# One early batch of norm statistics, a reordered zero fill and earlier gathers in a fused four-layer kernel on one Trainium2 core

**Trace summary.** One profiled execution on the slowest core, in us unless ns is written; L12 is line 12 of the kernel. 1 busy time (PEld: TensorE's weight loads), 2 busy tenths in 40 slices (PEclk: granted clock), 3 DMA queues, 4 the chain that ended last, 5 costly groups with the idle time before them and its releaser, 6 DMA issues.

```text
span 1491.7 us, 28462 instructions
## 1 busy us (share of the span) xinstructions
PE 1285.2 (86%) x9120; PEld 1141.4 (77%) x9120; DVE 1002.6 (67%) x2076; ACT 799.3 (54%) x1543; POOL 454.3 (30%) x495
## 2 busy tenths in 40 slices
PE   5665666059999999946999999999999999999996
PEld 4453544048888888835989989999899999998996
DVE  5665667437777777763867767667677676676665
ACT  4211221236666666633657666666666666666663
POOL 1145565721111111132632425216233251251010
PEclk9886888569999999977999999999999999999998
DMA  8992122248999999851101001001000010010000
GB/s 269 418 360 89 67 75 91 90 160 288 309 294 306 297 295 298 291 171 36 44 8 33 26 15 47 5 21 42 14 28 21 14 49 0 25 39 0 8 1 8
DMA packets 58381, 173.65 MB, mean 116 GB/s; under 512 B 10064, under 2 KB 26960, under 8 KB 56144
## 3 DMA queue, kind: packets, MB, share of 16 engines
q1 hardware_dynamic: 36096, 105.44, 20.0%
q0 software_dynamic: 21504, 67.13, 14.5%
q10 hardware_dynamic: 720, 0.28, 0.1%
HBM read 86.83 MB, written 85.98 MB: 116 GB/s over the span
## 4 chain that ended last, share of the span: by engine, by line
PE 61%; DVE 11%; DMA 11%; issue 7%; ACT 4%; POOL 3%; SPq 2%; another core or an unknown queue 1%; DVEq 0%; ACTq 0%; POOLq 0%
PE bank L788 17%; DMA experts<-in_moe_in 9%; PE bank L793 8%; PE bank L838 6%; PE bank L777 6%; PE bank L823 4%; PE bank L813 4%; PE bank L879 3%; PE bank L824 2%; PE bank L814 2%; POOL y_rows L421 2%; PE bank L708 2%; DVE experts L1470 1%; DVE experts L1483 1%
## 5 line engine op out<-in xcount | busy, mean ns | idle before, releaser
L788 PE MATMUL bank<-layer_r 128*128 128x256 f32 x2048 | 309.5, 289 | 11.1 <-issue 5.1
L1274 DVE TENSOR_TENSOR layer_r<-W,layer_r 128x1024 fp32r<-128x1024 f32 (+2 forms) x229 | 256.4, 1121 | 57.6 <-ACT layer_r L1111 57.6
L788 PEld LDWEIGHTS bank<-layer_r 128*128 128x128 f32 x2048 | 267.6, 192 | 16.0 <-issue 13.0
L1111 ACT ACTIVATE layer_r<-W 128x1024 fp32r<-128x1024 f32 (+2 forms) x226 | 221.8, 982 | 57.2 <-PE bank L838 36.7
L525 POOL TENSOR_TENSOR layer<-layer 128x256 f32<-128x256 f32 x120 | 87.4, 728 | 420.8 <-ACT layer L1186 420.4
L708 PE MATMUL bank<-experts_r 128*96 128x512 f32 x768 | 194.7, 402 | 4.4 <-DVE experts_r L1458 4.4
L498 POOL DMA_INDIRECT layer<-y_rows,layer x128 | 170.9, 1335 | 38.6 <-issue 30.4
L793 PE MATMUL bank<-layer_r 128*128 128x256 f32 x1024 | 175.7, 284 | 0.0
L708 PEld LDWEIGHTS bank<-experts_r 128*96 128x96 f32 x768 | 121.3, 163 | 53.3 <-issue 7.0
L421 POOL DMA_INDIRECT y_rows<-W x128 | 128.4, 1003 | 88.2 <-issue 55.3
L793 PEld LDWEIGHTS bank<-layer_r 128*128 128x128 f32 x1024 | 146.0, 192 | 0.0
(11 more groups left out here) (134 smaller groups left out, 2256.3 us busy)
## 6 DMA issues: line engine op xcount, KB each, us to landing
y_rows<-D SPq DMA_DIRECT2D x32, 1024.0 KB, 29.9
experts<-y_rows POOLq DMA_DIRECT2D x64, 512.0 KB, 4.4
y_rows<-experts SPq DMA_DIRECT2D x64, 512.0 KB, 4.4
W<-in_w SPq DMA_DIRECT2D x32, 416.0 KB, 5.0
experts<-in_moe_in SPq DMA_DIRECT2D x64, 192.0 KB, 4.8
experts<-in_moe_down SPq DMA_DIRECT2D x64, 96.0 KB, 4.5
y_rows<-W POOLq DMA_INDIRECT x128, 2.4
layer<-y_rows,layer POOLq DMA_INDIRECT x128, 3.0
```

Of the source, the lines that this page charges most:

```text
L788: pe.matmul(out, Whi1[s][:, c * step + at:c * step + at + P], x_[:, c, :], start=(n == 0 and c == 0 and x_ is hi), stop=False, skip_group_ ...
L1111: nc.scalar.activation(Whi1[i % 2][:, 0:W.shape[1]], W, ACT.Copy).then_inc(S["d_whi"], 1)
L1274: return nc.vector.tensor_tensor(dst, src, hi.bitcast(F32), ALU.subtract)
```

**Starting point.**

| | us |
|---|---|
| median of 3 runs | 1491.08 (1488.75 to 1492.0) |
| the profiled execution, its own time | 1493.45 |
| its span, first to last instruction | 1491.7 |
| busy: PE, PEld | 1285.2, 1141.4 |
| busy: DVE, ACT, POOL | 1002.6, 799.3, 454.3 |

**Reference program.**

```python
x = x + attention0(layernorm(x))     # 16 heads of 16, decayed linear attention
x = x + experts(layernorm(x))        # 64 experts, top 8, hidden 96, capacity 512 tokens
x = x + attention1(layernorm(x))     # 16 heads of 128, gated, RMS-normalised
x = x + ffn(layernorm(x))            # hidden 1024, gated

def experts(h):                      # all 2048 tokens
    scores, idx = top_k(softmax(h @ gate_w.T), 8)
    # a token's place in an expert is its rank; places beyond the capacity are dropped
    y[e] = (silu(xbuf[e] @ w_gate[e].T) * (xbuf[e] @ w_up[e].T)) @ w_down[e].T
    out[token] = sum over its 8 experts of score * y[expert, place]
```

**Change tried.** The first norm's statistics of sequences 2 to 7 are taken together in turn 0, with one power over twelve columns on GpSimd, into tiles of their own; the later turns have no `a_stats` and GpSimd's turn has no power for it. GpSimd's scatters are split five and eleven around the remaining power. The seven later sequences of the input are loaded from ScalarE's queue behind the small loads, and SyncE issues the fill without waiting for these. GpSimd waits, for each rank of the first sequence's gathers, only until the experts are stored that this rank can lie in: the ranks are taken in ascending order of slots, and the k-th lowest of eight experts is at most expert 56 + k. VectorE's combines of ranks 0 to 3 are put behind its steps of experts 59 to 62, that of rank 4 between the results of the last two experts, 5 and 6 behind the last result, and 7 behind the split of the first weights. The scaling of the output weights goes behind the first norm of layer 1, and the waits for it on ScalarE and TensorE move back. The gathered rows, slots and weights, which shared memory with the experts' stage, get memory of their own; a tile of layer 0 moves into the region of layer 1's weights.

```diff
 # SyncE
             sp.dma_start(nrm[:], norm1).then_inc(S["norm_loaded"], 16)
-            sp.wait_ge(S["small_loaded"], 16 * NSMALL)
-            sp.dma_start(X[:, TB:, :], x[:, TB:, :]).then_inc(S["x_loaded"], 16)
 
             sp.wait_ge(S["zeros_ready"], 1)
 # ScalarE
             act.dma_start(bo, b0out.partition_broadcast(P)).then_inc(S["small_loaded"], 16)
+            act.dma_start(X[:, TB:, :], x[:, TB:, :]).then_inc(S["x_loaded"], 16)
...
-            act.wait_ge(S["w1o_scaled"], 1)
             d_high3(0)
             d_front(0, False, range(1))
+            act.wait_ge(S["w1o_scaled"], 1)
             dturn(0, True, False)
 # GpSimd
-            rsqrt(pool, "a_var", "a_rstd", var[:], rstd[:], 1)
-            rsqrt(pool, "a_var", "a_rstd", var[:], rstd[:], 2)
+            for i, (lo, hi) in enumerate(STATS):
+                rsqrt(pool, "a_var", "a_rstd", varA[:, lo * TB:hi * TB], rstdA[:, lo * TB:hi * TB], i + 1)
...
-                    a_scatter(pool, b - 2, range(6))
+                    a_scatter(pool, b - 2, range(5))
                 if back:
                     rsqrt(pool, "a_var2", "a_rstd2", var2[:], rstd2[:], b)
                 if send:
-                    a_scatter(pool, b - 2, range(6, 11))
-                if ahead:
-                    rsqrt(pool, "a_var", "a_rstd", var[:], rstd[:], b + 3)
-                if send:
-                    a_scatter(pool, b - 2, range(11, TB * TOPK))
+                    a_scatter(pool, b - 2, range(5, TB * TOPK))
...
-            for s in range(2):
-                pool.wait_ge(b_stored[s], 16 * E // 2)
-            pool.wait_ge(S["b_ya"], E)
...
             slots_of(0)
             for k in range(TOPK):
+                top_expert = E - TOPK + k
+                pool.wait_ge(b_stored[0], 16 * (top_expert // 2 + 1))
+                pool.wait_ge(b_stored[1], 16 * ((top_expert + 1) // 2))
                 gather_rows(0, k)
 # TensorE
-            pe.wait_ge(S["w1o_scaled"], 1)
             pe.wait_ge(S["l1_loaded"], 16 * W1_PIECES)
...
+                    if isinstance(b, int) and b == 0 and h == OUT_SPLIT:
+                        pe.wait_ge(S["w1o_scaled"], 1)
 # VectorE
+        STATS = ((0, 1), (1, 2), (2, NB))
...
+            def a_stats(i):
+                lo, hi = (n * TB for n in STATS[i])
+                for t in range(lo, hi):
+                    nc.vector.bn_stats(bnA[:, t, :], X[:, t, :]).then_inc(S["a_ln_steps"], 1)
+                for t in range(lo, hi):
+                    if t == lo:
+                        dve.wait_ge(S["a_ln_steps"], lo + hi)
+                        dve.sem_inc(S["dve_carrier"], 1)
+                    nc.vector.bn_aggr(mvA[:, t, :], bnA[:, t, :]).then_inc(S["a_ln_steps"], 1)
+                dve.wait_ge(S["a_ln_steps"], 2 * hi)
+                nc.vector.tensor_scalar(varA[:, lo:hi], mvA[:, lo:hi, 1], EPS_LN, None, ALU.add
+                                        ).then_inc(S["a_var"], 1)
...
-                if b + 2 < NB:
-                    a_stats(b + 2)
+                if b == 0:
+                    a_stats(2)
...
+COMBINE_FROM = E - TOPK + 3
...
+        def column(t, k):
+            return t * TOPK + TOPK - 1 - k
...
                     b_down(e + 1, 1 - s)
+                    if isinstance(e, int) and e >= COMBINE_FROM:
+                        d_combine(0, e - COMBINE_FROM)
...
-            with dve.Fori(1, E // B2 - 1) as i:
+            with dve.Fori(1, E // B2 - 3) as i:
                 b_pair(i)
+            d_weights(0)
+            b_pair(E // B2 - 3)
+            b_pair(E // B2 - 2)
             b_mul(E - 1, 1)
             b_rest(E - 1, 1)
             b_result(E - 2, 0)
+            d_combine(0, E - 1 - COMBINE_FROM)
             b_result(E - 1, 1)
+            for k in range(E - COMBINE_FROM, TOPK - 1):
+                d_combine(0, k)
...
-            d_weights(0)
-            for k in range(TOPK):
-                d_combine(0, k)
+            d_combine(0, TOPK - 1)
             d_norm3(0)
             d_low3(0)
+            dve.wait_ge(S["norm_loaded"], 16)
+            for h in range(H1):
+                ins = nc.vector.tensor_scalar(out_weights(h), out_weights(h), nrm[:, h:h + 1], 0.5,
+                                              ALU.mult, ALU.mult)
+            ins.then_inc(S["w1o_scaled"], 1)
             dturn(0, True, True, False)
```

More of the change, by code:

```diff
@@ L138, in build @@
         rstd2 = sb("rstd2", [P, TB])
-        half = sb("half", [P, TB])
+        half = sb("half", [P, T // P])
+        rows = sb("rows", [P, TB * RING, D])
+        sidx = sb("sidx", [P, TB * TOPK], I32)
+        wcur = sb("wcur", [P, TB * TOPK])
         def region(tensor):
@@ L187, in build @@
         PX = [take_s([DC, HQ, 2, SEQ]) for _ in range(2)]
-        PJ = [take_s([HQ, DC, 2, P]) for _ in range(2)]
+        PJ = [take([HQ, DC, 2, P]) for _ in range(2)]
         cst = take([NCONST])
@@ L225, in build @@
         scat = [take([TB * TOPK], I32) for _ in range(SENDS)]
+        bnA = take([T // P, 6])
+        mvA = take([T // P, 2])
+        varA = take([T // P])
+        rstdA = take([T // P])
         take, take_r = stage(("experts", EXPERT_WORDS, F32), ("experts_r", EXPERT_R_WORDS, F32R))
@@ L247, in build @@
         vD = take([TB, C1])
-        wcur = take([TB * TOPK])
         PD = [take([3, P]) for _ in range(2)]
@@ L428, in rsqrt @@
             pool.wait_ge(S[ready], n)
-            pool.tensor_tensor(r, v, half[:, 0:TB], ALU.pow).then_inc(S[done], 1)
+            pool.tensor_tensor(r, v, half[:, 0:v.shape[-1]], ALU.pow).then_inc(S[done], 1)
         @block.gpsimd
@@ L436, in _, with turn @@
             pool.wait_ge(S["half_ready"], 1)
-            rsqrt(pool, "a_var", "a_rstd", var[:], rstd[:], 1)
-            rsqrt(pool, "a_var", "a_rstd", var[:], rstd[:], 2)
-            def turn(b, ahead, back, send):
+            for i, (lo, hi) in enumerate(STATS):
+                rsqrt(pool, "a_var", "a_rstd", varA[:, lo * TB:hi * TB], rstdA[:, lo * TB:hi * TB], i + 1)
+            def turn(b, back, send):
                 if send:
@@ L450, in turn @@
                 if send:
[L451 to L455 removed]
+                    a_scatter(pool, b - 2, range(5, TB * TOPK))
             for b in range(NB + 1):
[L458 removed]
+                turn(b, b > 0, b > 1)
             a_scatter(pool, LASTB)
@@ L1264, in xtile @@
                     X[:, bass.ds(b * TB + t, 1), :].rearrange("p a d -> p (a d)")
-            def a_stats(b):
-                variances(lambda t: xtile(b, t), bn, mv, var, "a_ln_steps", 4, b, "a_var")
-            def a_norm(b):
-                scale_rows(lambda t: xtile(b, t), xhA, mv, rstd, b, "a_rstd", (("a_xT_ps", b),), "a_xhat")
+            def a_stats(i):
[10 more added lines that the diff above has]
+                                        ).then_inc(S["a_var"], 1)
+            def a_norm(b):
+                after(dve, "a_xT_ps", b)
+                dve.wait_ge(S["a_rstd"], min(b + 1, len(STATS)))
+                for t in range(TB):
+                    n = b * TB + t
+                    ins = nc.vector.tensor_scalar(xhA[:, t, :], X[:, n, :], mvA[:, n, 0:1], rstdA[:, n:n + 1],
+                                                  ALU.subtract, ALU.mult)
+                ins.then_inc(S["a_xhat"], 1)
             def low_part(dst, src, hi):
@@ L1484, in b_result, with d_combine, d_weights @@
                                       ).then_inc(S["b_yb"], 1)
+            def d_combine(b, k):
+                for t in range(TB):
+                    dve.wait_ge(d_row[column(t, k)], b * 16 + 16)
+                if k:
+                    dve.wait_ge(S["d_comb_steps"], b * COMB_STEPS + TB * k)
+                for t in range(TB):
+                    c = column(t, k)
+                    nc.vector.scalar_tensor_tensor(
+                        out=xtile(b, t), in0=rows[:, row_at(t, k), :], scalar=wcur[:, c:c + 1],
+                        in1=xtile(b, t), op0=ALU.mult, op1=ALU.add).then_inc(S["d_comb_steps"], 1)
+            def d_weights(b):
+                after(dve, "d_comb_steps", b * COMB_STEPS)
+                nc.vector.tensor_scalar(wcur[:], WGT[:, b, :] if isinstance(b, int) else
+                                        WGT[:, bass.ds(b, 1), :].rearrange("p a n -> p (a n)"),
+                                        1.0, None, ALU.mult).then_inc(S["d_wcur"], 1)
+                dve.wait_ge(S["d_wcur"], b + 1)
             def b_pair(i):
```

32 lines of the change are left out of this document (4 added, 28 removed).

**Outcome.** The edit saved 0.68% of the run time.

| | before | changed |
|---|---|---|
| median of four runs | 1491.15 us | 1480.7 us |
| lowest to highest | 1488.75 to 1492.0 | 1479.9 to 1483.07 |
| the profiled execution, and its span | 1493.45, 1491.7 | 1483.07, 1481.4 |

The ratio is 0.9932, with a 95% interval of 0.9915 to 0.9948: faster, by 7.8 to 12.7 us, 0.7% of the time. The forecast was 1476.4 in a range of 1469 to 1484. The time lies in the range and the sign is right; of the 14.7 us forecast, 10.4 came.

A forecast was written before the change was run, and what follows sets the result against it. Bounds named: TensorE's waits, behind sixteen gathers before layer 1 and in layer 0, where the zero fill holds up GpSimd. Gathers 18.7 less 8.8 in the experts, plus 4.8 in layer 0, gain 14.7 us: 1476.4, range 1469 to 1484.

The forecast's parts named there:

- the forecast's case: Whole kernel: layer 0 gains 4.8 us, the gathers 18.7, the experts lose 8.8; 14.7 us net, chance 0.60.
- the 3.5 us forecast for it: Layer 0, turn 3: would end at 138.3, by the fill's pace, 3.5 us ahead of 141.80.
- Gathers, the gain: Gap from the last expert's store to layer 1's transposes: 12.9 us in place of 31.6, so 18.7 us gained.
- The price in the experts: Last experts: first combine 6.2 us late behind GpSimd's queue, slower TensorE 1.3, three more combines 1.3; 8.8 us lost.
- Turn 0: Layer 0, first turn: batched statistics make it 4.7 us longer (3.7 to 11.1), delaying the starts of turns 1 and 2.
- the price of 0 for the power's width: GpSimd in turn 0: the power over twelve columns in place of two taken at 0 us, between 0 and 4.4.
- The fill: Start of layer 0: zero fill issued ahead of the input's rest ends 2.2 us earlier, bounds 0 and 6.1.
- The wait of about 4 us for the second norm's power in turn 3: Layer 0, turn 3: a sign of being right, VectorE's wait for that power at about 4 us.
- 1478.6: Rival, layer 0: the fill ends no earlier, layer 0 gains 2.6 us; time 1478.6, chance 0.12.
- 1482: Rival, layer 0: the input's rest lands late, 11.2 us more; time 1478 to 1486, middle 1482, chance 0.15.
- The gathers' crawl: Rival, last experts: gathers crawl beside the experts' loads, 29.9 us landing, time 1502; slower beyond 19.0 us, chance 0.05.
- the rival without a wait: Rival, last experts: gathers land before VectorE comes, 8.8 us more gained; time 1467.6, chance 0.05.

The follow-up runs named there:

- e0: The changed kernel unaltered, run again as the measure for the runs beside it on the same chip: 1481.52 us, ratio to before 0.9951.
- e3: The changed kernel with the first norm's statistics taken turn by turn and the zero fill behind the input's rest, both as in the kernel before: 1480.09 us.
- e4: The changed kernel with GpSimd's first pair of gathers and the slots' copy ahead of the load of the last expert's rows: 1475.69 us.
- e5: The changed kernel with the first combine two steps later (COMBINE_FROM = 61 for 59), gathers unmoved: 1474.78 us.
- e1: The changed kernel with the first norm's statistics taken turn by turn again, early fill and early gathers kept: 1476.66 us.
- e2: The changed kernel with the input's rest back on SP's queue ahead of the zero fill, batch and early gathers kept: 1481.41 us.
- e7: The changed kernel with statistics turn by turn and the first combine at step 61: 1467.94 us, ratio to before 0.9856.
- e9: The changed kernel with statistics turn by turn, first gathers ahead of the last expert's load and COMBINE_FROM = 60: 1468.6 us, ratio to before 0.9853.

**Why the prediction was right, and which terms were mis-sized.**

By stage, in us, from the marks and the spans (forecast, the profiled execution of the changed kernel, and that of e0):

| | forecast | changed | e0 |
|---|---|---|---|
| layer 0, to the experts' transposes | -4.8 | -3.6 | -4.3 |
| experts, to the last result | +8.8 | +11.2 | +7.9 |
| last result to layer 1's transposes | -18.7 | -19.4 | -19.0 |
| layer 1, to the end | 0 | +1.5 | +0.6 |
| sum | -14.7 | -10.3 | -14.8 |

Behind layer 0 the forecast's case took place, but for one combine (rank 4, below). In layer 0 the sum came nearer than its parts, which is luck in part: turn 3 gave 1.5 of the 3.5 us forecast for it, and layer 0 of e3 gains 3.3 without batch or early fill. The medians, 10.4 and 7.5 us, say that the gain was put some 4 to 7 us too high. The profiled execution of the kernel before, from which these columns count, is 2.4 above its median, and that of e0 is 2.9 under its own, so e0's -14.8 confirms nothing.

**Gathers, the gain.** Right within 0.7 us. Scaling the output weights at nothing was right as well: it ends at 679.02 (674.55 and 4.47), ahead of ScalarE's next value tile at 680.27.

**The price in the experts.** The mechanism and its place were right, and e4 and e5 show both: GpSimd's in-order queue. From where VectorE reaches the first combine (628.34, which is 635.90 less the wait; 632.01 before) to the last result pass 30.84 us instead of 19.57. That is a price of 11.3 us, 10.1 in e0, where 8.8 was forecast, and it has three parts. The table has less for e0 because the steps ahead of that place ran 2.2 us faster there.

- The wait was 7.56 and 6.60, forecast 6.2: the first pair landed up to 6.0 us after its issue, where 4.4 was taken.
- From the first combine to the last expert's product (653.74; 632.01 to 647.60 before) are 2.2 us more in both executions, for the combines within the steps and the slower TensorE together, where 2.6 was taken. The transposes and the twelve matmuls of gate and up behind the stop take 1.97 and 4.67, where the ones before it took 1.04 and 3.02, but VectorE waits only 0.56 us for them.
- From that product to the last result are 5.44 us instead of 3.98 (5.27 in e0), which the sum put at nothing. It said that ranks 4 to 6 are combined behind the last experts' results; rank 4 stands between the last two. Its combine at 658.38 starts 1.91 us late. The profile names no releaser, but its second gather was issued at 653.19, gathers landed in up to 5.1 us there, and the last result is next in VectorE's queue. In e5, with a rank there that was stored earlier, 3.97 us pass from product to last result. So the gain of e5 has about 1.3 us of this.

**Turn 0.** The ten bn_stats were right within 0.4, 3.3 us (4.01 less 0.74) for a forecast of 3.7, and ten more aggregates took 0.65 for 1.0. The mis-sized term is the price of 0 for the power's width: the addition of 128x256 was the wrong neighbour. The power takes 2.27 over twelve columns and 0.69 over two, and VectorE waits 2.46 where it had 0.88, 1.6 us more. From the start of the statistics to the norm pass 7.72 us for 2.21: 5.5 longer, not 4.7. The norm itself came 6.4 us later; the other 0.9 was there before these statistics began (40.74 for 39.81), and its cause stays open. Behind the norm TensorE had waited 6.87 us (1.37 in the kernel before) and its granted clock was 0.50 from 48 to 52, where it was 1.00. Its transposes, the next eight matmuls and four more took 1.11, 2.09 and 1.34 us in place of 0.66, 1.14 and 1.13. These 1.6 us the sum left out, and the turns' ends moved by 8.1 to 8.4.

**The fill.** Its end came 7.9 us earlier (6.4 in e0), against 2.2 and a bound of 6.1. The order alone brought 4.0 (117.66 to 113.69, e3 to e1), inside the bounds. What the batch adds can't be told: where the fill is early and the first scatter of turn 3 waits for it, that scatter goes between 111.41 and 114.34 with the batch (five executions) and between 113.16 and 114.38 without (three), and with the late fill it goes at 116.20, 117.66 and 119.29 (e2, e3, the kernel before). So turn 3 ended by VectorE's own pace and not by the fill's, the other way round than forecast: 140.27, not 138.3. The wait of about 4 us for the second norm's power in turn 3, named as a sign of being right, did not come: that norm waited for nothing (123.60).

**Layer 1**, at nothing in the sum, lost 0.6 to 1.5; the 48 matmuls of its first value tiles, which start at the lower clock in both kernels (0.50 and 0.51 over their first 4 us), took 14.03 and 13.92 in e0 where the kernel before has 12.79.

**The rivals.** Their times of 1478.6 and 1482 lie nearer to 1480.7 than the forecast, but their mechanisms did not happen: the fill ended earlier, and the input's rest earlier too. The delay laid on it, 11.2 us, was 4.8: it took 12.8 to 13.3 us in all nine executions with the new order and 8.2 to 8.3 in the three with the old. The rule of the Trainium skill, "DMA: Bandwidth & Descriptors", section "Queues, rings and completion order", that a DMA engine alternates between queues, agrees with that; no run here separates the fill from the constants and weights that load at the same time. The gathers' crawl stayed at 5.0 to 6.6 us, under the 19.0 from which it would have decided. Two small slips of the working changed nothing: the lower bound of layer 0 comes out at -0.1, not -0.2, and the rival without a wait would have kept the 1.3 us of the combines.

**What to carry to other kernels.**

Weigh the parts of one change against each other, not only against the kernel before: a batch that is hidden by a wait stops being hidden as soon as another part takes that wait away, and here the early fill was worth 5.8 us only without the batch. Before putting a transfer ahead of its old place, write down the whole queue of the engine that issues it, and put the first consumer behind the moment that this queue allows; do the same for each later consumer that stands ahead of a result; one constant (the first combine two steps later) was worth 6.7 us. For an operation at a new width no row may be at hand; then keep a bound for it in the sum, and don't take the row of another operation of that engine for it.

**What the runs showed of the hardware that was not expected.**

- GpSimd's power goes by width: 0.69 to 0.75 us for 128x2, 2.27 for 128x12, some 0.16 us a column, where an addition of 128x256 takes 0.73.
- A gather lands in 5.0 to 6.6 us beside the experts' loads (e4), against 2.9 in the gap before layer 1 in the kernel before.
- Kernels with the same layer 0 (changed, e0, e4, e5) start the experts at 307.68, 306.97, 307.10 and 309.03, those with e1's (e1, e7, e9) at 302.22, 302.37 and 301.05, and one execution's experts can be 3.3 us longer than another's (351.50 and 348.24).
